# GRU behind an attention: n pieces of the input product in column groups, r_pairs in PSUM, first seeds from the biased rows

## The diff under test

- An n piece's matmul over one feature tile becomes four, each with 32 columns of weights into 32 partitions of the sum, as the r and z pieces are made.
- `r_pairs` (the scan's first operand, zeros and r in turn) moves from SBUF into the PSUM bank `turned`, beside r's first half and the scan's result; VectorE zeroes the bank.
- The opening: the seeds of step 0 are read from `seed_rows` and not from `even_seeds`; only the first four pieces (r, z, n 0, n 1) are made ahead of step 0, the other two within it, between the matmuls of its two halves; step 1 is seeded at the end of step 0. The zeroing of `odd_seeds` is cut into eight parts, one behind each of the steps 0 to 7.

```diff
@@ -62,6 +62,7 @@
 BLOCK = DK // B
 BLOCKS = D // BLOCK
 Y_LAG = 4
+ODD_STEPS = 8
 
 LOADS = [range(0, 3), range(3, 6), range(6, 8)]
 
@@ -73,6 +74,7 @@
     return [("r", block, 0), ("z", block, 0)]
 
 
+RZ_SHARES = len(rz_shares(0))
 FIRST_SHARES = rz_shares(0) + [("n", 0, m) for m in range(KF)]
 SHARES, FILL_AT = list(FIRST_SHARES), {}
 for n in range(1, BLOCKS):
@@ -679,7 +681,6 @@
 
     turned_z = [sb(f"turned_z_{p}", [P, DK, PC]) for p in range(PARTS)]
     late_turned_r = sb("late_turned_r", [P, DK, PC])
-    r_pairs = [sb(f"r_pairs_{p}", [P, B, PC, 2]) for p in range(PARTS)]
     z_triples, h_triples = ([sb(f"{g}_{p}", [P, B, PC, 3]) for p in range(PARTS)] for g in ("z_triples", "h_triples"))
 
     r_sums = [ps(f"r_sums_{i}") for i in range(2)]
@@ -689,7 +690,9 @@
 
     turned = ps("turned")
     turned_r = [turned[:, 0:GATE].rearrange("p (o c) -> p o c", c=PC), late_turned_r]
-    n_pre = [turned[:, GATE + B * PC * 2 * p:GATE + B * PC * 2 * (p + 1)] for p in range(PARTS)]
+    PAIRS = B * PC * 2
+    n_pre, r_pairs = ([turned[:, at + PAIRS * p:at + PAIRS * (p + 1)] for p in range(PARTS)]
+                      for at in (GATE, GATE + PARTS * PAIRS))
 
     wih, whh = pre.wih, pre.whh
     h0_made, zeroed, rows_zeroed = sem("h0_made"), sem("zeroed"), sem("rows_zeroed")
@@ -726,7 +729,7 @@
 
             sp.wait_ge(biased, n + 1)
             if n == 1:
-                sp.wait_ge(odd_set, 1)
+                sp.wait_ge(odd_set, ODD_STEPS)
             for b in range(B):
                 sp.dma_start(seeds[n % 2][b:P:DK, :, :], seed_rows[b:P:B, :]).then_inc(seed_in, 16)
 
@@ -747,7 +750,6 @@
         pool.tensor_tensor(bias[:, :], biases[:, 0, :], biases[:, 1, :], ALU.add).then_inc(bias_made, 1)
         for p in range(PARTS):
 
-            pool.memset(r_pairs[p][:, :, :, :], 0.0).then_inc(zeroed, 1)
             pool.memset(z_triples[p][:, :, :, 0], 0.0).then_inc(zeroed, 1)
             pool.memset(z_triples[p][:, :, :, 1], -1.0).then_inc(zeroed, 1)
 
@@ -798,8 +800,10 @@
 
         def seeds_of(t):
 
+            if t == 0:
+                return seed_rows
             n, at = divmod(t, BLOCK)
-            if at == 0:
+            if at == 0 or t == 1:
                 act.wait_ge(seed_in, 16 * B * (n + 1))
             return seeds[n % 2][:, at, :]
 
@@ -816,22 +820,23 @@
             act.activation(y_rows[:, :], y_turned[:, :], ACT.Copy).then_inc(y_copied, 1)
 
         act.wait_ge(pre.loaded, 16 * pre.loads)
-        act.wait_ge(rows_zeroed, 1)
+        act.wait_ge(rows_zeroed, 2)
         for i in range(PARTS):
             evacuate(i)
-        act.wait_ge(zeroed, 3 * PARTS)
+        act.wait_ge(zeroed, 2 * PARTS)
         act.activation(early[:, :], z_triples[0][:, 0, :, 0], ACT.Sigmoid)
-        for i in range(PARTS, len(FIRST_SHARES)):
-            evacuate(i)
+        act.wait_ge(biased, 1)
         act.wait_ge(opened, 1)
         seed_r(0)
-        for p in range(PARTS):
-            seed_zn(0, p)
-        seed_r(1)
+        seed_zn(0, 0)
+        for i in range(RZ_SHARES, RZ_SHARES + PC):
+            evacuate(i)
+        seed_zn(0, 1)
 
         def gate(p, t):
             act.wait_ge(r_turned[p], t + 1)
-            act.activation(r_pairs[p][:, :, :, 1], turned_r[p][:, 0:B, :], ACT.Sigmoid).then_inc(pairs_made[p], 1)
+            act.activation(r_pairs[p].rearrange("p (b c i) -> p b c i", b=B, i=2)[:, :, :, 1],
+                           turned_r[p][:, 0:B, :], ACT.Sigmoid).then_inc(pairs_made[p], 1)
 
         def update(p, t):
             act.wait_ge(z_turned[p], t + 1)
@@ -846,9 +851,15 @@
             gate(0, t)
             update(0, t)
             gate(1, t)
-            if t + 1 < D:
+            if t == 0:
+                for i in range(RZ_SHARES + PC, len(FIRST_SHARES)):
+                    evacuate(i)
+            elif t + 1 < D:
                 seed_zn(t + 1, 0)
             update(1, t)
+            if t == 0:
+                seed_r(1)
+                seed_zn(1, 0)
             if t + 1 < D:
                 seed_zn(t + 1, 1)
             if t + 2 < D:
@@ -863,9 +874,8 @@
     def _(dve):
         dve.wait_ge(pre.loaded, 16 * pre.loads)
         dve.memset(gi_rows[:, :], 0.0).then_inc(rows_zeroed, 1)
+        dve.memset(turned[:, :], 0.0).then_inc(rows_zeroed, 1)
         dve.tensor_copy(states[:, 0, :, :, :, 2], h0[:, :, :, :]).then_inc(h0_made, 1)
-        dve.wait_ge(biased, 1)
-        dve.memset(seeds[1][:, :, :], 0.0).then_inc(odd_set, 1)
 
         def turn_r(t, p):
             return dve.transpose(turned_r[p][:, :, :].rearrange("p o c -> p c o"),
@@ -881,7 +891,7 @@
         def scan_n(t, p):
             dve.wait_ge(pairs_made[p], 2 * (t + 1))
 
-            dve.tensor_tensor_scan(n_pre[p], flat(r_pairs[p]), flat(n_pairs[p][:, t, :, :, :]), 0.0,
+            dve.tensor_tensor_scan(n_pre[p], r_pairs[p], flat(n_pairs[p][:, t, :, :, :]), 0.0,
                                    ALU.mult, ALU.add).then_inc(npre_made[p], 1)
 
         def scan_state(t, p):
@@ -891,17 +901,24 @@
                                    ALU.mult, ALU.add).then_inc(state_made[p], 1)
 
         for t in range(D):
-            if t % CH == 0:
+            if t % CH == 0 and t > 0:
                 dve.wait_ge(gi_made, shares_until("n", t // CH))
             dve.wait_ge(r_done, t + 1)
             turn_r(t, 0)
             turn_n_and_z(t, 0)
+            if t == 0:
+                dve.wait_ge(gi_made, RZ_SHARES + PC)
             scan_n(t, 0)
             turn_r(t, 1)
             scan_state(t, 0)
             turn_n_and_z(t, 1)
+            if t == 0:
+                dve.wait_ge(gi_made, len(FIRST_SHARES))
             scan_n(t, 1)
             scan_state(t, 1)
+            if t < ODD_STEPS:
+                steps = BLOCK // ODD_STEPS
+                dve.memset(seeds[1][:, steps * t:steps * (t + 1), :], 0.0).then_inc(odd_set, 1)
         dve.wait_ge(state_made[1], D)
         dve.wait_ge(y_done, CHUNKS - 1)
         for k in range(PC, KF):
@@ -922,9 +939,10 @@
                                    xT[:, f, BLOCK * n:BLOCK * n + BLOCK, :].rearrange("p s b -> p (s b)"),
                                    wih[:, f, cols:cols + PAIR], start=first, stop=last)
             else:
-                cols = RZ + P * m
-                mm = pe.matmul(gi_sum[i % 2][:, 0:CB], wih[:, f, cols:cols + P],
-                               xT[:, f, chunk_steps(n), :].rearrange("p s b -> p (s b)"), start=first, stop=last)
+                for j in range(KF):
+                    cols = RZ + P * m + DK * j
+                    mm = pe.matmul(gi_sum[i % 2][DK * j:DK * j + DK, 0:CB], wih[:, f, cols:cols + DK],
+                                   xT[:, f, chunk_steps(n), :].rearrange("p s b -> p (s b)"), start=first, stop=last)
             if last:
                 mm.then_inc(gi_summed, 1)
 
@@ -960,7 +978,7 @@
                 mm = pe.matmul(bank[DK * j:DK * j + DK, 0:PAIR], zeros[:, 0:DK], zeros[:, :], start=True, stop=True)
         mm.then_inc(opened, 1)
         pe.wait_ge(pre.loaded, 16 * pre.loads)
-        for i in range(len(FIRST_SHARES)):
+        for i in range(RZ_SHARES + PC):
             for f in range(KF):
                 input_share(i, f)
         pe.wait_ge(h0_made, 1)
@@ -977,6 +995,10 @@
             r_of_both(t, 2)
             r_of_both(t, 3).then_inc(r_done, 1)
             zn(t, 0, 3).then_inc(zn_done[0], 1)
+            if t == 0:
+                for i in range(RZ_SHARES + PC, len(FIRST_SHARES)):
+                    for f in range(KF):
+                        input_share(i, f)
             pe.wait_ge(zn_seeded[1], t + 1)
             for k in range(KF - 1):
                 zn(t, 1, k)
```

## The computation

```python
x = x + attention(x, cond_2048, Wq, Wo)              # x: (16, 256, 512)
def cell(h, x_t):                                    # h: (16, 512), 256 steps
    gi = x_t @ W_ih + b_ih                           # W_ih: (512, 1536)
    gh = h @ W_hh + b_hh
    i_r, i_z, i_n = split(gi); h_r, h_z, h_n = split(gh)
    r = sigmoid(i_r + h_r)
    z = sigmoid(i_z + h_z)
    n = tanh(i_n + r * h_n)
    h = (1 - z) * n + z * h
    return h, h
x = x + scan(cell, cond_2048, x)
```

## Where the time went without the edit

| | |
|---|---|
| time, median of 3 | 928.42 us |
| profiled execution: its own time / its span | 926.58 us / 923.8 us |
| spans of the 8 cores | 915.3 to 923.8 us |
| PE busy | 873.8 us (95%) |
| DVE / ACT / POOL busy | 510.8 (55%) / 451.3 (49%) / 196.4 us (21%) |
| scan for n's argument (L884), x512 | mean 183 ns |
| scan for the state (L890), x512 | mean 183 ns |
| granted TensorE clock from 120 to 130, 130 to 140, 148 to 196 us | 1.00, 0.83, 1.00 |
| share of the chain that ended last: PE / DVE / ACT | 73% / 8% / 3% |

### One profiled run, no edit

One profiled execution on the slowest core, in us unless ns is written; L12 is line 12 of the kernel. 1 busy time (PEld: TensorE's weight loads), 2 busy tenths in 40 slices (PEclk: granted clock), 3 DMA queues, 4 the chain that ended last, 5 costly groups with the idle time before them and its releaser, 6 DMA issues.

```text
span 923.8 us, 58712 instructions; the slowest of 8 cores (915.3 to 923.8 us)
## 1 busy us (share of the span) xinstructions
PE 873.8 (95%) x26214; PEld 694.2 (75%) x26214; DVE 510.8 (55%) x2664; ACT 451.3 (49%) x2439; POOL 196.4 (21%) x614
## 2 busy tenths in 40 slices
PE   5698989999999999999999999999999999999997
PEld 1132368888888888888888888888888888888776
DVE  3668455555555555555555555555555555555554
ACT  1245535455555554545455545554555554554554
POOL 2587721111111121111111111111111211111111
PEclk8799999999999999999999999999999999999999
DMA  7786300000000000000000000000000000000000
GB/s 128 125 190 156 109 11 5 12 5 13 5 12 5 13 5 24 5 13 5 9 8 5 13 5 24 5 13 4 13 4 13 4 25 5 13 5 11 6 5 14
DMA packets 13919, 24.20 MB, mean 26 GB/s; under 512 B 1858, under 2 KB 10722, under 8 KB 13668
## 3 DMA queue, kind: packets, MB, share of 16 engines
q1 hardware_dynamic: 13668, 20.46, 10.1%
HBM read 9.91 MB, written 1.05 MB: 12 GB/s over the span
## 4 chain that ended last, share of the span: by engine, by line
PE 73%; DVE 8%; ACT 3%; issue 1%; DMA 1%; POOL 0%; SPq 0%; ACTq 0%
PE zn_sums L945 39%; PE r_sums L945 29%; PE gi_sum L921 3%; DVE turned L871 3%; DVE n_pairs L876 2%; PE gi_sum L926 2%; ACT z_triples L838 2%; DVE states L890 2%; ACT h_triples L841 1%; DVE turned_z L878 1%; DMA even_seeds<-seed_rows 1%; PE y_turned L938 0%; POOL seed_rows L760 0%; SPq L731 0%; ACT y_rows L816 0%
## 5 line engine op out<-in xcount | busy, mean ns | idle before, releaser
L945 PE MATMUL zn_sums<-whh,states 128*2 128x128 f32 x16384 | 550.7, 273 | 1.0 <-issue 0.5
L945 PEld LDWEIGHTS zn_sums<-whh,states 128*2 128x2 f32 x16384 | 418.1, 85 | 38.4 <-issue 3.3
L945 PE MATMUL r_sums<-whh,states 128*2 128x128 f32 x8192 | 321.6, 273 | 19.9 <-DVE states L890 16.9
L945 PEld LDWEIGHTS r_sums<-whh,states 128*2 128x2 f32 x8192 | 193.3, 85 | 82.6 <-DVE states L890 66.0
L767 POOL COPY h_triples<-states 128x4 f32<-128x4 f32 x512 | 97.7, 191 | 669.2 <-DVE states L890 669.2
L871 DVE STREAM_TRANSPOSE turned<-r_sums 128x64 f32<-128x64 f32 x256 | 68.0, 266 | 261.1 <-PE r_sums L945 261.1
L834 ACT ACTIVATE r_pairs<-turned 128x4 f32<-128x4 f32 x256 | 44.8, 175 | 286.8 <-DVE turned L871 286.8
L876 DVE STREAM_TRANSPOSE n_pairs<-zn_sums 128x64 f32<-128x64 f32 x512 | 155.0, 303 | 2.5 <-PE zn_sums L945 2.2
L838 ACT ACTIVATE z_triples<-turned_z 128x4 f32<-128x4 f32 x512 | 106.3, 208 | 99.2 <-DVE turned_z L878 98.9
L890 DVE TENSOR_TENSOR_SCAN states<-z_triples,h_triples 128x12 f32<-128x12 f32 x512 | 93.8, 183 | 88.1 <-ACT h_triples L841 62.7
L878 DVE STREAM_TRANSPOSE turned_z<-zn_sums 128x64 f32<-128x64 f32 x512 | 106.6, 208 | 0.0
(11 more groups left out here) (89 smaller groups left out, 424.7 us busy)
## 6 DMA issues: line engine op xcount, KB each, us to landing
wih<-in_wih SPq DMA_DIRECT2D x4, 768.0 KB, 5.4
whh<-in_whh SPq DMA_DIRECT2D x4, 768.0 KB, 6.6
keys<-q_hi SPq DMA_DIRECT2D x12, 128.0 KB, 3.4
qrys<-q_hi SPq DMA_DIRECT2D x12, 128.0 KB, 3.5
even_seeds<-seed_rows SPq DMA_DIRECT2D x16, 96.0 KB
odd_seeds<-seed_rows SPq DMA_DIRECT2D x16, 96.0 KB
x_proj<-in_x SPq DMA_DIRECT2D x4, 256.0 KB, 3.5
keys<-q_mid SPq DMA_DIRECT2D x8, 128.0 KB, 4.4
```

The costliest lines, as they stand in the source:

```text
L945: mm = pe.matmul(bank[DK * j:DK * j + B, 0:PAIR], states[:, t, k // PC, :, k % PC, 2], whh[:, k, j, at:at + PAIR], start=False, stop=(k == ...
```

## Forecast, written ahead of the run

The GRU's steps, a loop from state to next state of 3.00 us, were taken to bound the kernel. 928.4 us less 7.2 us (n pieces) and 4 us (opening) gave 917.2 us, between 905 and 924 us.

## On the chip

The edit hardly moved the run time (-0.46%).

The kernel after takes 927.48 us (median), against 928.52 us for the kernel before beside it: ratio 0.9954, 95% interval 0.9936 to 0.9972. It is faster by 0.5%, where 1.2% was forecast, and its time lies above the range of 905 to 924 us. One thing has to be known to read these numbers: in nearly all of its 21 executions cores 4 to 7 had a lower granted TensorE clock than cores 0 to 3, and the ratio leaves out 12 of them, while the median holds all 21.

The account below looks back on a forecast made before the run.

Parts of the forecast that it names:

- The clock: In the opening, TensorE no longer idles before step 0, so its matmuls should keep the full clock; no size given.
- The n pieces in column groups cost nothing, 48 steps lose 0.15 us each, 7.2 us: In GRU steps holding part of an n piece: column groups cut 3.15 us to the usual 3.00 us, 7.2 us over 48.
- the r and z steps show that such a filler is free: In GRU steps with r or z filler: the period is 3.00 us, the filler hiding behind VectorE and ScalarE.
- The opening gives 4 us: At the GRU's start: step 1's first matmul comes at about 132.4 us, not 136.41 us, 4 us less.
- The steps named: In the opening: seeds from biased rows start step 0 some 5 us earlier; two n pieces inside it take back about 2 us.
- r_pairs in PSUM changes nothing: In n's argument: only the scan's duration counts on the loop, taken as unchanged with its operand in PSUM.
- The way to slower: In each step's two scans: a PSUM operand adds 30 ns, 15.4 us over 256 steps, giving 932.6 us; over 2% slower: 0.03.

## Looking back

### Why the prediction was wrong

The main cause of the measured outcome is TensorE's clock. On the cores that kept it the change gave about 8 us (cores 0 to 3: median span 920.2 to 912.4 us), but cores 4 to 7 spent spells of 3.9 to 13.1 us at 0.81 of the full clock. The slowest, core 6, had 13 of them, 107 us together, and ended at 924.6 us. From the start of step 1 to that of step 255 it took 782.9 us, against 769.9 us on the mean of cores 0 to 3. In two later measurements the same program took 915.04 us, against 923.60 us for the kernel before beside it (ratio 0.9909), and 918.45 against 925.31 us (0.9941); in all nine executions no core was below 0.981 on the mean.

Without the spells the change gave 8.6 and 6.9 us, where 11.2 us was forecast. Taken off the 928.5 us of the first measurement that is 920 to 922 us, an estimate: inside the range, above the 917 us. That the two later times themselves lie so near 917 us is in part luck, as the kernel before was 3 to 5 us faster there.

Point by point:

- *The clock.* The prediction has a word on it for the opening alone and lets all steps run at full clock; for its loss within the steps it has no term. This is the step that failed and that put the time outside the range. It rested on one profile of the kernel before, in which all cores kept 0.984 to 0.988. In its place the runs showed 0.964 to 0.979 on cores 4 to 7 in the profiled execution, and 13 us more on the slowest core.
- *The n pieces in column groups cost nothing, 48 steps lose 0.15 us each, 7.2 us.* The period was right: 3.15 us became 3.00 us. The sum was too large, because "the r and z steps show that such a filler is free" held for the usual step and not for all. The 48 n steps took 151.7 to 151.8 us per core with full pieces and 145.8 to 146.0 us with column groups (means of eight cores, in three profiles without spells each), some 5.8 us less, and the steps without filler gave back 0.5 to 1.2 us. On one chip, with all else equal, a core took 773.5 us from step 1 to step 255 with full pieces and 768.4 us with column groups, so the term was worth 5.1 us. The kernel's time fell by only 2.8 us there (921.27 to 918.45 us), because the slowest core took 773.9 us with column groups. Short halts of TensorE are part of the difference. One such halt on core 3 of the kernel after, in an n step, timeline of TensorE:

```profile
597.36 1.25 PE L963 MATMUL zn_sums<-whh,states 128*2 128x128 f32 x35
599.00 0.28 PE L963 MATMUL zn_sums<-whh,states 128*2 128x128 f32 x3 [0.38 <-issue]
```

  Thirty-five matmuls of a step's last forty had run; the next came 0.38 us after they ended, with nothing in the profile that it waited for. TensorE's weight loads on that core sum these waits so, before and after (us in total, times, longest):

```profile
PEld zn_sums L945 <- issue: 0.9, 4, 0.3
...
PEld zn_sums L963 <- issue: 3.4, 11, 0.7
```

  The cores differ: the sums run from 0.2 to 3.3 us before (mean 1.0) and from 0.2 to 3.9 us after (mean 2.5). Whether slack in a step takes such halts up is not shown: with the same filler in three steps of four rather than in twelve steps in a row, a core took 767.3 us from step 1 to step 255 on the same chip, against 768.4 us, which is little beside the spread of the cores (766.3 to 773.9 us). What halts the engine was not tested.
- *The opening gives 4 us.* From the attention's end to the first gate of step 1 it gave 3.6 us (16.4 us before, 12.8 us in the kernel after in a measurement without spells, means of eight cores). The steps named were right: earlier seeds, the two n pieces inside step 0, hardly a gap ahead of it. Part of the 3.6 us is the clock. In the profile of the kernel before the granted clock fell to its lower level on seven cores, behind a gap of 3 us on the slowest, and their step 0 lasted 4.3 to 4.6 us; on the eighth core it did not fall, step 0 lasted 3.0 us, and the opening took 15.0 us. After, no core lost the clock there.
- *r_pairs in PSUM changes nothing, since the scan is on the loop and the sigmoids that write r are not.* Right: the scan took 182 ns against 183, the sigmoids 17 and 30 ns less, and a step without filler 3.00 us on both sides. The way to slower that the prediction named, a longer scan, did not occur.

What sets the spells off is not settled. In the first measurement 13 of 18 began in steps with an n piece, and only one began behind the last n piece, 20 us later; that points at these steps. But they are also the last of twelve filled steps in a row, and on core 6 the first three spells began within 0.6 us after the issue of the second of the DMAs that spread the seeds of the next 16 steps. These DMAs alone are not enough: on core 6 they ran three times more after the last spell, and no spell followed. Nor are the n steps in column groups enough. On another occasion these column groups, put alone into the kernel before, took 922.91 against 925.56 us without a spell in the profiled execution (though in two of its nine executions, of 936 and 1000 us, cores 4 and 5 or 4 to 7 had a lower clock), and the whole change showed none in the two later measurements. So the chip, or its state at that time, seems to be part of it; on which chip the first measurement ran is not on record. Nor are they needed for a lower clock: in one execution of the kernel before cores 4 to 7 had 0.83 to 0.85 (1027 us). And with a pause put back behind each n step of the kernel after, cores 6 and 7 had 0.96 in one execution of four (945 us).

Whether the kernel before had some spells in the first measurement too is open; its median there was 928.5 us, against 923.6 to 925.6 us in the others, and the clocks of its executions beyond the profiled one are not on record. Whether full n pieces would have stayed free of spells there could not be tried, since no profiled execution met them again. The kernel with the filler in three steps of four, which takes the long run of filled steps apart, took 916.17 and 915.48 us; that is also the smallest ratio of all (0.9891 and 0.9900). But it does not keep the clock: in 4 of its 11 executions the cores of one die had 0.81 to 0.89, and they took 988 to 1022 us.

The Trainium skill, page "TensorE: Matmul & The Clock Gate", section "Seeing it yourself", tells of a peak-current limiter that takes a whole die to 13/16 of the clock, 0.81, and holds it there while the load lasts. The level agrees with the 0.81 measured here. In the profiled execution the rest differs, and the measurement decides: the spells took pairs of cores (4 and 5, 6 and 7) at different times and lasted 3.9 to 13.1 us. The longest executions come nearer to the page: in the one of 1022.42 us, with the filler in three steps of four, cores 0 to 3 had 0.807 to 0.823 on the mean and cores 4 to 7 0.984 to 0.990. That this limiter makes the spells is not shown.

TensorE's weight loads idled 0.22 us ahead of each full n piece before (48 times, 10.7 us in all), and this did vanish with the column groups. The waits of the weight loads on core 3, before; the second line is that of the full 128x128 transposes of y:

```profile
PEld gi_sum L926 <- issue: 10.7, 48, 0.2
PEld y_turned L938 <- issue: 2.4, 12, 0.2
```

and after:

```profile
PEld y_turned L956 <- issue: 2.4, 12, 0.2
```

The Trainium skill, page "TensorEngine Tiling (Array Packing)", section "Key Properties", says that a change of tiling mode drains TensorE; the trace agrees, as the n pieces that share the steps' column groups started their weight loads without that pause, while the transposes of y, which the change left as they were, kept it.

### What to carry to other kernels

Filler that uses the tile shape of the work around it can start behind it without a pause, which was worth 0.15 us in each of 48 steps here. But not all of such a sum need arrive: of 7.2 us a core kept 5.1 us on the mean, and the slowest core, which sets the time, 2.8 us. When a change makes TensorE's steps denser on all cores, look at the granted clock core by core and in more than one measurement before judging it: the same program came to ratios from 0.991 to 0.995.

### What was not expected of the hardware

- The granted clock has a place between its two levels: 0.81, for 3.9 to 13.1 us at a time in the profiled execution, in pairs of cores, on one die and not the other. A step then lasts 3.2 to 3.4 us in place of 3.0.
- ScalarE's small sigmoid is faster into PSUM than into SBUF: 175 to 158 ns with its input in PSUM, 207 to 177 ns with its input in SBUF. The Trainium skill, page "ScalarE: Activation LUTs", section "Step-by-step: what each stage is for", says that PSUM is the faster target for ScalarE; the trace agrees.
- VectorE's scan over 8 elements takes the same time with its first operand in PSUM (182 ns) as in SBUF (183 ns).
